# Sixteen-image attention block: both moved tiles written in one step, other steps for the statistics, one normalization on ScalarE, and another order at the end

## What was changed

1. SyncE's queue writes both moved tiles of a couple in step `i % 4 == 2`, instead of one there and one in the next step.
2. Statistics are read in steps 3, 7, 11, 15 and loaded in steps 0, 3, 6, 9, instead of 7, 9, 11, 13 and 6, 8, 10, 12.
3. The fourth channel tile is normalized by ScalarE in step 42 instead of by VectorE in step 41. VectorE's other three use a contiguous pattern instead of every second element.
4. In the last image the weights and the residual are loaded in steps 52 to 59. The last pair is divided and split in two halves by VectorE and ScalarE instead of whole by GpSimd, and the last quarter of the projection goes by halves.
5. One wait of GpSimd at the very start is gone.

```diff
-STAT_SLOTS = [7, 9, 11, 13]
+STAT_SLOTS = [3, 7, 11, 15]
+STAT_LOADS = [0, 3, 6, 9]
-NORM_SLOTS = [31, 33, 35, 41]
+NORM_SLOTS = [31, 33, 35]
+LAST_NORM_SLOT = 42
+LAST_W_LOADS = [52, 53]
+LAST_RES_LOADS = [55, 56, 57, 59]
...
-                    if by_moves(i):
+                    if i % 4 == 2:
                         write_turned(P, i)
+                        write_turned(P, i + 1)
...
-                        if (k := found(STAT_SLOTS, q + 1)) is not None:
+                        if (k := found(STAT_LOADS, q)) is not None:
                             load_stat(n + 1, k)
...
-            for i in range(2):
-                sp.wait_ge(h_lo_done[i], 2 * N_IMG)
...
-            for m in range(KT):
-                sp.dma_start(last_res(m), x[LAST, m * P128:(m + 1) * P128, :]).then_inc(last_res_in[m], 16)
...
-            for c in range(PROJ):
-                last_projection(c, KT - 1).then_inc(proj_done, 1)
+            for half in range(2):
+                pe.wait_ge(last_a_hi, half + 1)
+                pe.wait_ge(last_a_lo, half + 1)
+                for m in range(KT):
+                    last_projection(2 * m + half, KT - 1).then_inc(proj_done, 1)
...
+            def last_h32_tile(m):
+
+                k = KT - 1
+                act.wait_ge(x_in[k], 16 * x_loads(m, k))
+                act.wait_ge(coef_step, COEF_STEPS * (m + 1))
+                nc.scalar.activation(x_home(k), x_home(k), ACT.Identity, bias=gn_c[:, k:k + 1], scale=gn_a[:, k:k + 1]
+                                     ).then_inc(last_h32_done, 1)
...
-                every_other = x_home(k).rearrange("p (s e) -> p e s", e=2)
-                nc.vector.tensor_scalar(every_other, every_other, gn_a[:, k:k + 1], gn_c[:, k:k + 1],
+                nc.vector.tensor_scalar(x_home(k), x_home(k), gn_a[:, k:k + 1], gn_c[:, k:k + 1],
...
+            for half in range(2):
+                own = U[:, PAIRS - 1, half * HALF:(half + 1) * HALF]
+                nc.vector.tensor_tensor(own, own, R[:, half * HALF:(half + 1) * HALF], ALU.mult).then_inc(last_mul, 1)
...
-            divide_pair(PAIRS * N_IMG - 1, PAIRS - 1, PAIRS * N_IMG * GRP)
-            a_lo_pair(PAIRS * N_IMG - 1, PAIRS - 1)
```

More of the change, by code:

```diff
@@ L293, in build @@
         a_lo_done = sem("a_lo_done")
+        last_mul = sem("last_mul")
+        last_a_hi = sem("last_a_hi")
+        last_a_lo = sem("last_a_lo")
         moved_lo_done = sem("moved_lo_done")
@@ L517, in _, with load_last_w, load_last_res @@
                 move_q(0, 0, half)
+            def load_last_w(m):
+                sp.wait_ge(scores_done, (PAIRS * N_IMG - 1) * TILES)
+                w = w_scr[3 * PAIRS + m].rearrange("p (a s) -> p a s", a=2)
+                sp.dma_start(K[:, 0, m - WRING, :, 0:HALF].bitcast(fp32), w).then_inc(last_w_in, 16)
+            def load_last_res(m):
+                if m < 2:
+                    sp.wait_ge(h_lo_done[0], 2 * N_IMG)
+                elif m == 2:
+                    sp.wait_ge(v_lo_done, PAIRS * N_IMG * PIECES)
+                else:
+                    for half in range(2):
+                        sp.wait_ge(q_moved[half], PAIRS * N_IMG * 32)
+                sp.dma_start(last_res(m), x[LAST, m * P128:(m + 1) * P128, :]).then_inc(last_res_in[m], 16)
             def body(n, has_prev, has_next):
@@ L565, in body @@
                         store_res(n - 1, c)
+                    if not has_next and (k := found(LAST_W_LOADS, q)) is not None:
+                        load_last_w(WRING + k)
+                    if not has_next and (k := found(LAST_RES_LOADS, q)) is not None:
+                        load_last_res(k)
                     if has_next:
-                        if (k := found(STAT_SLOTS, q + 1)) is not None:
+                        if (k := found(STAT_LOADS, q)) is not None:
                             load_stat(n + 1, k)
@@ L606, in _ @@
             sp.wait_ge(res_out[1], LAST * (16 * PROJ // RES))
-            for c in range(PROJ):
-                m, half = c // 2, c % 2
+            for e in range(PROJ):
+                m, half = e % KT, e // KT
                 cols = slice(half * HALF, (half + 1) * HALF)
-                sp.wait_ge(res_done, LAST * PROJ + c + 1)
+                sp.wait_ge(res_done, LAST * PROJ + e + 1)
                 sp.dma_start(out[LAST, m * P128:(m + 1) * P128, cols], last_res(m)[:, cols]).then_inc(last_out, 16)
@@ L942, in body @@
                         a_hi_pair(n * PAIRS + j, j % PAIRS)
+                    if has_next and q == LAST_NORM_SLOT:
+                        last_h32_tile(n + 1)
                     for k in H_HI_AT.get(q, ()) if has_next else ():
@@ L957, in _ @@
             o_copy(7, PAIRS * N_IMG * GRP)
-            a_hi_pair(last_pair, PAIRS - 1)
+            for half in range(2):
+                cols = slice(half * HALF, (half + 1) * HALF)
+                act.wait_ge(last_mul, half + 1)
+                nc.scalar.copy(a_hi[:, PAIRS - 1, cols], U[:, PAIRS - 1, cols]).then_inc(last_a_hi, 1)
         @block.vector
@@ L1179, in _ @@
             o_add(last_pair, PAIRS - 1, 7, PAIRS * N_IMG * GRP)
-            for c in range(PROJ):
+            dve.wait_ge(o_add_done, PAIRS * N_IMG * GRP)
+            dve.wait_ge(r_in, PAIRS * N_IMG * 32)
+            for half in range(2):
+                own = U[:, PAIRS - 1, half * HALF:(half + 1) * HALF]
+                nc.vector.tensor_tensor(own, own, R[:, half * HALF:(half + 1) * HALF], ALU.mult).then_inc(last_mul, 1)
+            for half in range(2):
+                cols = slice(half * HALF, (half + 1) * HALF)
+                dve.wait_ge(last_a_hi, half + 1)
+                nc.vector.tensor_tensor(a_lo[:, PAIRS - 1, cols], U[:, PAIRS - 1, cols], as32(a_hi[:, PAIRS - 1, cols]),
+                                        ALU.subtract).then_inc(last_a_lo, 1)
+            for e in range(PROJ):
+                c = e % KT * 2 + e // KT
                 m, cols = c // 2, slice(c % 2 * HALF, (c % 2 + 1) * HALF)
-                dve.wait_ge(proj_done, LAST * PROJ + c + 1)
+                dve.wait_ge(proj_done, LAST * PROJ + e + 1)
                 dve.wait_ge(last_res_in[m], 16)
```

22 lines of the change are left out of this document (9 added, 13 removed).

## What the kernel has to compute

```python
h = _group_norm(x, norm_w, norm_b)                       # 32 groups
qkv = jnp.einsum('nchw,oc->nohw', h, qkv_w) + qkv_b[None, :, None, None]
q, k, v = jnp.split(qkv, 3, axis=1)                      # 8 heads x 64
attn = jnp.einsum('nhds,nhdt->nhst', q, k) * HEAD_DIM ** (-0.5)
attn = jax.nn.softmax(attn, axis=-1)
out = jnp.einsum('nhst,nhdt->nhds', attn, v)
out = jnp.einsum('nchw,oc->nohw', out, proj_w) + proj_b[None, :, None, None]
return out + x
```

## Where the time went without the edit

| what | value |
|---|---|
| median of 3 runs | 4074.11 us (4072.78 to 4075.68) |
| profiled execution, its own time | 4077.44 us |
| span of the profile | 4075.7 us |
| TensorE (PE) busy | 3943.4 us, 97% |
| VectorE, ScalarE, GpSimd busy | 3053.7, 2892.8, 2912.8 us |
| mean granted TensorE clock | 0.987 of full |

### One profiled run, no edit

The page is one execution under the profiler, slowest core; times in us unless marked ns, Lnnn a source line. Parts: engine busy times, 40 slices in busy tenths (PEclk is TensorE's granted clock), DMA queues, the critical chain, the costliest instruction groups (busy, mean ns, idle before and its releaser), DMA issues.

```text
span 4075.7 us, 65288 instructions
## 1 busy us (share of the span) xinstructions
PE 3943.4 (97%) x23168; PEld 3416.3 (84%) x23168; DVE 3053.7 (75%) x3920; ACT 2892.8 (71%) x4881; POOL 2912.8 (71%) x1867
## 2 busy tenths in 40 slices
PE   7999999999999999999999999999999999999997
PEld 5878888888888888888888888888888888888885
DVE  6877777777777777777777777777777777777774
ACT  5677777777777777777777777777777777777763
POOL 3677777777776776777777767777767777677763
PEclk9999999999999999999999999999999999999998
DMA  7778787787877777777787877878778787777785
GB/s 227 238 204 242 214 247 236 223 245 220 247 223 240 234 227 234 228 238 227 232 238 222 243 224 234 243 213 249 228 224 237 223 242 235 229 236 233 222 235 169
DMA packets 798868, 937.80 MB, mean 230 GB/s; under 512 B 62928, under 2 KB 596688, under 8 KB 798544
## 3 DMA queue, kind: packets, MB, share of 16 engines
q1 hardware_dynamic: 798544, 933.63, 76.7%
HBM read 521.81 MB, written 310.90 MB: 204 GB/s over the span
## 4 chain that ended last, share of the span: by engine, by line
PE 80%; DVE 7%; DMA 6%; SPq 3%; issue 1%; POOL 1%; ACT 1%; POOLq 0%; ACTq 0%
PE ps_f L638 28%; PE ps_o L730 21%; PE ps_s L709 20%; PE ps_t L693 9%; DMA x_t<-x 4%; DVE nmax L968 3%; SPq L466 2%; DVE prob L980 2%; DMA p_scr<-prob 1%; DVE pt_lo L974 1%; PE ps_o L683 1%; DVE bn L1025 1%; DMA pt_lo<-p_scr 1%; SPq L440 1%; SPq L441 1%
## 5 line engine op out<-in xcount | busy, mean ns | idle before, releaser
L968 DVE TENSOR_REDUCE nmax<-ps_s 128x1 f32<-128x1024 f32 x1024 | 1241.2, 1213 | 773.9 <-PE ps_s L709 771.2
L1225 POOL TENSOR_TENSOR pt_lo<-pt_lo,pt_hi 128x1024 fp32r<-128x1024 f32 x512 | 1233.0, 2408 | 543.3 <-ACT pt_hi L846 516.0
L833 ACT ACTIVATE prob<-ps_s,nmax 128x1024 f32<-128x1024 f32 x1024 | 1147.8, 1121 | 304.8 <-DVE nmax L968 272.6
L709 PE MATMUL ps_s<-K,Q 128*128 128x512 f32 x4096 | 1150.3, 403 | 36.0 <-DMA p_scr<-prob 30.6
L730 PE MATMUL ps_o<-pt_hi,V 128*128 128x256 f32 x4096 | 1044.1, 293 | 23.1 <-DVE U L997 9.7
L638 PE MATMUL ps_f<-h_hi,w_ring 128*128 128x512 f32 x3024 | 1014.0, 396 | 0.0
L730 PE MATMUL ps_o<-pt_lo,V 128*128 128x256 f32 x4096 | 1009.5, 284 | 0.0
L841 ACT CAST pt_hi<-ps_t 128x512 fp32r<-128x512 f32 x1024 | 552.3, 590 | 629.2 <-PE ps_t L693 627.3
L709 PEld LDWEIGHTS ps_s<-K,Q 128*128 128x128 f32 x4096 | 736.0, 190 | 174.4 <-issue 34.2
L730 PEld LDWEIGHTS ps_o<-pt_hi,V 128*128 128x128 f32 x4096 | 779.7, 190 | 86.5 <-DVE V L985 45.6
L730 PEld LDWEIGHTS ps_o<-pt_lo,V 128*128 128x128 f32 x4096 | 785.0, 192 | 2.7
(11 more groups left out here) (101 smaller groups left out, 3391.3 us busy)
## 6 DMA issues: line engine op xcount, KB each, us to landing
p_scr<-prob SPq DMA_DIRECT2D x2048, 128.0 KB, 2.9
pt_lo<-p_scr SPq DMA_DIRECT2D x512, 512.0 KB, 4.2
w_ring<-w_scr SPq DMA_DIRECT2D x251, 512.0 KB, 4.5
K<-K SPq DMA_DIRECT2D x256, 256.0 KB, 5.4
x_t<-x SPq DMA_DIRECT2D x64, 512.0 KB, 6.2
Q<-kq SPq DMA_DIRECT2D x256, 128.0 KB, 3.1
R<-r_scr SPq DMA_DIRECT2D x128, 256.0 KB, 4.1
res<-x SPq DMA_DIRECT2D x120, 256.0 KB, 3.7
```

The costliest lines, as they stand in the source:

```text
L709: last = nc.tensor.matmul(ps_s[:, i % 2, half * HALF:(half + 1) * HALF], Q[:, par, hd, t * P128:(t + 1) * P128], keys, start=(hl == 0), st ...
L833: nc.scalar.activation(prob[:, home(i), :], ps_s[:, i % 2, :], ACT.Exp, bias=nmax[:, i % 2:i % 2 + 1], accum_out=rsum[:, par, i:i + 1]).th ...
L968: nc.vector.tensor_reduce(nmax[:, i % 2:i % 2 + 1], ps_s[:, i % 2, :], AX, ALU.max, negate=True).then_inc(max_done, 1)
L1225: nc.gpsimd.tensor_tensor(moved_half(pt_lo, half), moved_half(pt_lo, half).bitcast(fp32), moved_half(pt_hi, half).bitcast(fp32), ALU.subtr ...
```

## Measured

Faster: a run takes 1.8% less time than it did.

The changed kernel takes **4000.2 us** (median of 4 runs, 3993.1 to 4003.2) against 4073.45 us before (median of 4). The ratio is 0.9823, with a 95% interval of 0.9800 to 0.9846: 1.8% faster. 4020 was forecast, with a range of 3982 to 4048. The profiled execution has a span of 3995.8 us, 79.9 less than the 4075.7 before; the sum of the prediction said 54. Three of its four terms came out near what was measured. The fourth, the loss at the image boundary, was taken much too large: its new wait is in the trace, but smaller, and the slow clocks that it expected there are not.

The account below looks back on a forecast made before the run. TensorE, busy 97% of the span, was taken as the bound. Terms 46 + 28.5 + 16.5 - 37 = 54 us off 4077.4 gave 4023.4, and 3.3 lower for the median: 4020 us, range 3982 to 4048.

Parts of the forecast that it names:

- Steps 10 to 13: Writes and statistics: TensorE's wait for moved tiles and VectorE's for input go; gain 46 us, bounds 30 and 48.6.
- Steps 41 to 43: Norm of `R` leaves VectorE, so TensorE's step 43 wait falls from 1.75 to 0.8 us; gain 28.5, bounds 13 and 31.
- The end: Last image: waits for weights and last division go, the last matmuls run faster; gain 16.5 us, bounds 12 and 18.
- The image boundary: Steps 62 to 4: late residual load and an added input load delay a read; loss 37 us, bounds 0 and 60.
- I take seven of 13, at 1.7: 12 us: Boundary: the new step 4 wait leaves a slow clock at seven of 13 boundaries, 1.7 us each, 12 us lost.
- a new wait of 1.9 us: Step 4: TensorE waits for an exponential behind the late read, at 13 boundaries; 25 us lost.
- `res` comes 2.0 us later: Boundary: the residual load for chunk 7, issued behind four writes, delays `res`, its store and the next weight load by 2.0 us.
- What the input load costs the read: Boundary: a 512 KB input load ahead of the last two moved tiles' read delays it by its whole transfer, 1.4 us.
- the wait moves to step 14: Rival: key copies and query move land too late in step 14, 43 us lost again, 4063 us; chance 0.1.
- ScalarE blocks on the query move: Rival: late second query move in steps 14, 30, 46 costs TensorE 63 us, 4083 us; chance 0.04.
- step 43 unchanged: Rival: ScalarE's extra norm delays the exponential, the wait stays 1.75 us, 28.5 us less gain, 4048 us; chance 0.08.
- No new wait at the boundary: Rival: the read lands early enough, so the 37 us loss between images does not occur, 3983 us; chance 0.2.

Follow-up runs that it names:

- pair_only: The kernel before with the paired writes alone, statistics and their loads in their old steps: 4179.7 us, ratio 1.0267.
- read_first: The changed kernel with the first input load issued in step 1, behind the read of the last two moved tiles, instead of step 0: 3996.1 us, ratio 0.9818.
- res_first: The changed kernel with the query move and residual load ahead of the second tile's writes again in step 62: 3984.8 us, ratio 0.9787.
- both_first: The changed kernel with step 62's residual load ahead of the second tile's writes and the first input load behind the read: 3981.7 us, ratio 0.9783.
- pair_load_ahead: The kernel before with the paired writes, each input load issued ahead of its step's writes, statistics in their old steps: 4025.5 us, ratio 0.9896.
- stat_only: The kernel before with only the new steps for input loads and statistics: 4035.5 us, ratio 0.9913.
- norm_step42: The kernel before with VectorE normalizing the fourth channel tile in step 42 instead of step 41: 4041.4 us, ratio 0.9933.

## Afterwards

### Why the prediction came out 20 us too high

Its sum of 54 us was made against the profiled execution, so it stands here against the 79.9 us between the two spans; by the medians of the runs it was 73.

- **Steps 10 to 13**: 46 forecast, 47.9 measured. The query move in step 14 was no problem, as argued. But the text gave one gain for two edits, writes and input loads, and did not see that one depends on the other. Alone they give +103 us and -43 us of span: the paired writes need the earlier input loads, or a place for these ahead of the writes (-47 alone then).
- **Steps 41 to 43**: 28.5 forecast, 30.6 measured. The remaining wait was forecast at 0.8 and is 0.82 us; ScalarE's normalization takes 1.24 us, not 1.05, and is hidden. The 2.4 us kept back for slow clocks were not needed.
- **The end**: 16.5 forecast, 18.1 measured in the changed kernel and 16.8 alone. The adds on VectorE, which the prediction let limit the last 24 matmuls at 6.0 us, did not: TensorE ran through them in 5.73 us without a wait, at clock 1.00.
- **The contiguous pattern** was costed at nothing: the normalizations of `x_t` have a median of 0.82 us and a longest of 1.29 before, and 0.82 and 1.28 with the contiguous pattern.
- **The image boundary: this is the step that failed, in size.** -37 forecast, -19.9 measured, 17 of the 26 us between 54 and 79.9. Three parts of it were off. (1) *"I take seven of 13, at 1.7: 12 us"*: the granted clock was 1.00 at the start (steps 0 to 8) of every one of images 2 to 14. (2) *"a new wait of 1.9 us"*, 25 us, rested on image 6 alone. There it is 1.74; over 13 images steps 3 and 4 grew by 11.6 us, and by 2.2 in pair_only, where the residual was as late but no input load stood ahead of the read. The read landed 2.9 us later on average, not 3.4, and TensorE came later too, because of (3). (3) *"`res` comes 2.0 us later"* was followed only through its store. It lands 2.5 us later on average, and VectorE's 2.8 us before it in image 6 delayed what stands behind it: 8.2 us in step 1, which no term held.
- **What the input load costs the read**: the prediction took its whole transfer, 1.4 us. From issue to landing (means over images 2 to 14) the order of the two was worth 0.4 to 0.5 us: 7.82 with the load ahead in the changed kernel against 7.32 behind in read_first, 7.34 in res_first against 6.90 in both_first. Against no input load near the read it cost 0.7 to 1.0: 7.09 in pair_only, where the residual is late too, and 6.39 before the change. These means are rough, since three other kernels with res_first's order gave 7.30, 7.52 and 7.65. The Trainium skill (DMA: Bandwidth & Descriptors, "Queues, rings and completion order") states that each DMA engine consumes its descriptors in ring order; that a load ahead therefore delays a read by its whole transfer was the prediction's own step from there, and these numbers do not bear it out.
- **The rest**, 3 us, is small gains in steps 9, 24, 40 and 56 (1.9, 1.4, 1.2 and 0.9 us over images 1 to 14), from which no term was made, less what image 0 lost.

The rivals "the wait moves to step 14", "ScalarE blocks on the query move" and "step 43 unchanged" did not come about. "No new wait at the boundary" would have given 3983; the truth lies between it and the forecast.

### What to carry to other kernels

When a transfer is moved ahead of others on an in-order queue, list what it now delays, and follow each late transfer twice: through the queue, and through everything that stands behind its consumer on that engine. Of two edits that touch one queue the gain of one can depend on the other: here the same writes cost 103 us or win 47, by the place of the input loads. And work out such a wait over all images before it is multiplied; one image can be the worst of thirteen.

### What the hardware showed beyond that

- **The same wait does not always leave a slow clock.** Step 43 waits 1.74 to 1.92 us in every image of three kernels, and the 1.2 GHz level follows it in ten of 14 images before the change, in eight with pair_load_ahead, and in two with stat_only (a granted clock of 0.84 to 0.85 over steps 42 and 43 instead of 1.00). The same stretch, images 1 to 14, with stat_only, against 140.25:

```profile
sum 127.41, PE 101.35 PEld 82.44 DVE 111.23 ACT 102.75 POOL 117.66; mean PE 7.24 PEld 5.89 DVE 7.94 ACT 7.34 POOL 8.40
```

  So 12.8 us were won at a place that stat_only does not touch, with the waits as they were. What decides it was not found. Each count is from one execution, and executions of one kernel differ too: the mean clock was 0.987 in the profiled execution of the kernel before, and 0.989 to 0.993 in its 32 other runs. The bounds of a forecast should hold both cases.
- **VectorE stood still for GpSimd.** The normalization of `R` took 0.81 us in image 0's preparation, where GpSimd did nothing beside it, and 2.2 to 2.4 us in the 15 images. In each of the 15 a GpSimd operation had begun 0.6 to 0.7 us earlier, and the normalization ended 0.55 to 0.57 us after that one's end. With norm_step42 it met another GpSimd operation, nearer to its end, and again it ended 0.55 to 0.56 us after it, in all 15: after 1.04 to 1.06 us, once after 1.70. GpSimd's next operation, begun meanwhile, took some 2.75 us instead of 2.4. So the 2.23 us of the earlier trace rows are 1.67 us until GpSimd's operation ended and 0.56 after, for work that takes 0.81 us alone, and those 0.56 are the same whether the two had overlapped for 1.7 to 1.8 us or for 0.5. That VectorE did next to nothing while GpSimd's operation ran is read from this; the trace does not show it directly. Image 6, GpSimd before the change and GpSimd and VectorE with norm_step42 (two GpSimd operations in one line, the first until 1699.25):

```profile
1706.95 2.41 POOL L1194 TENSOR_TENSOR h_lo<-x_t,h_hi 128x1024 fp32r<-128x1024 f32 x1 [0.89 <-ACT h_hi L883]
```

```profile
1696.87 5.21 POOL L1225 TENSOR_TENSOR pt_lo<-pt_lo,pt_hi 128x1024 fp32r<-128x1024 f32 x2 [0.43 <-ACT pt_hi L846]
1698.75 1.05 DVE L1060 TENSOR_SCALAR R<-R,gn_ac 128x1024 f32<-128x1024 f32 x1
```

  The Trainium skill (SBUF — State Buffer, "Who interferes with whom") states that the two share a pair of ports which whoever issues first holds for a whole instruction, for VectorE's two-port modes; these 30 durations agree. ScalarE's same operation took 1.24 to 1.25 us in all images, beside GpSimd or not.
